# Edge attention of a four-layer graph network on one core: two gather passes against one pass with a running softmax

**Profiler page.** One profiled execution on the slowest core, in us unless ns is written; L12 is line 12 of the kernel. 1 busy time (PEld: TensorE's weight loads), 2 busy tenths in 40 slices (PEclk: granted clock), 3 DMA queues, 4 the chain that ended last, 5 costly groups with the idle time before them and its releaser, 6 DMA issues.

```text
span 3673.3 us, 52277 instructions
## 1 busy us (share of the span) xinstructions
PE 2826.1 (77%) x10761; PEld 1817.0 (49%) x10762; DVE 2192.5 (60%) x7181; ACT 681.7 (19%) x1768; POOL 1696.0 (46%) x2010
## 2 busy tenths in 40 slices
PE   1067777758978777777688788777777999998998
PEld 0044444446755444443566676632333666445754
DVE  5866666646633888887788888667775000652002
ACT  0012222210023222222100000025552000552000
POOL 0757777765500777777577777400000222002443
PEclk6578888879999888888687867667788999999999
DMA  3034422248811444434333333303332444004886
GB/s 98 32 79 113 111 100 101 100 138 257 257 56 55 107 107 107 107 105 99 77 104 103 103 105 104 58 19 125 124 129 92 145 139 146 1 1 130 278 270 230
DMA packets 317554, 423.42 MB, mean 115 GB/s; under 512 B 182658, under 2 KB 227936, under 8 KB 317062
## 3 DMA queue, kind: packets, MB, share of 16 engines
q0 software_dynamic: 105264, 324.88, 29.5%
q1 hardware_dynamic: 208072, 92.62, 9.4%
q10 hardware_dynamic: 3982, 3.24, 0.3%
HBM read 312.03 MB, written 112.79 MB: 116 GB/s over the span
## 4 chain that ended last, share of the span: by engine, by line
PE 28%; DVE 13%; issue 4%; DMA 4%; POOL 4%; ACT 3%; DVEq 1%; ACTq 0%; POOLq 0%
PE PSA L875 15%; PE PSA L999 5%; POOL G L470 4%; DVE S L1567 3%; PE PSA L1054 2%; DMA G<-tab_v,srci 2%; DVE S L1568 1%; PE PSA L1056 1%; PE PSA L1000 1%; DMA G<-tab_k,srci 1%; DVE acc L1291 1%; ACT L765 1%; DVE work L1495 1%; DVE stats L1296 1%; DMA G<-tab_A 0%
## 5 line engine op out<-in xcount | busy, mean ns | idle before, releaser
L488 POOL DMA_DIRECT2D G<-tab_A x375 | 201.9, 539 | 1086.5 <-PE PSA L875 621.2
L470 POOL DMA_INDIRECT G<-tab_k,srci x448 | 426.3, 952 | 299.5 <-DMA tab_v<-KV 163.2
L451 POOL DMA_INDIRECT tab_m<-G,posi x448 | 438.0, 978 | 175.7 <-issue 106.7
L470 POOL DMA_INDIRECT G<-tab_v,srci x448 | 435.4, 972 | 164.4 <-issue 86.0
L893 PE MATMUL PSA<-ident,oh 128*128 128x128 f32 x896 | 308.2, 344 | 218.4 <-DVE oh L1280 215.0
L999 PE MATMUL PSA<-work,oh 128*128 128x256 f32 x896 | 408.6, 549 | 49.2 <-DVE work L1495 37.3
L629 ACT COPY ohT<-PSA 128x128 f32<-128x128 f32 x896 | 238.4, 266 | 1057.8 <-PE PSA L893 1026.0
L1280 DVE TENSOR_SCALAR oh<-iota_f,dstl 128x128 f32<-128x128 f32 x1344 | 404.3, 302 | 6.8 <-DVE near L1416 4.4
L902 PE MATMUL PSA<-X,ohT 128*128 x896 | 360.0, 495 | 44.2 <-DVE G L1309 22.6
L953 PE MATMUL PSA<-Q,ohT 128*128 x896 | 359.3, 492 | 16.4 <-ACT ohT L629 8.1
L893 PEld LDWEIGHTS PSA<-ident,oh 128*128 128x128 f32 x896 | 146.3, 163 | 441.1 <-DVE oh L1280 414.9
(11 more groups left out here) (325 smaller groups left out, 4054.1 us busy)
## 6 DMA issues: line engine op xcount, KB each, us to landing
G<-tab_A POOLq DMA_DIRECT2D x375, 320.0 KB
tab_A<-G SPq DMA_DIRECT2D x125, 320.0 KB, 2.1
G<-tab_m SPq DMA_DIRECT2D x224, 129.0 KB, 3.2
G<-tab_m POOLq DMA_DIRECT2D x224, 129.0 KB
WT<-tab_m SPq DMA_DIRECT2D x544, 1.0 KB
rec<-tab_rec SPq DMA_DIRECT2D x448, 6.5 KB
tab_m<-G,posi POOLq DMA_INDIRECT x448
G<-tab_k,srci POOLq DMA_INDIRECT x448
```

The costliest lines, as they stand in the source:

```text
L451: pool.indirect_dma_start(tab_m[0:E, :], bass.IndirectOffsetOnAxis(ap=posi[:, t:t + 1], axis=0), G[:, t % GR, :MW], None, bounds_check=E - ...
L470: pool.indirect_dma_start(G[:, t % GR, :p.w], None, p.table, bass.IndirectOffsetOnAxis(ap=srci[:, t:t + 1], axis=0)).then_inc(p.rows[t % G ...
```

**Starting point.**

| what | before |
|---|---|
| median of three runs | 3679.47 us |
| profiled execution, span | 3673.3 us |
| TensorE busy, mean granted clock | 2826.1 us (77%), 0.837 |
| VectorE busy | 2192.5 us (60%) |
| GpSimd busy | 1696.0 us (46%) |
| ScalarE busy | 681.7 us (19%) |
| HBM traffic | 116 GB/s over the span |

**Task.**

```python
q = (nfeat @ Wq.T).reshape(n, HEADS, HEAD_DIM) / SCALING
k = (nfeat @ Wk.T).reshape(n, HEADS, HEAD_DIM)
v = (nfeat @ Wv.T).reshape(n, HEADS, HEAD_DIM)
attn = jnp.einsum('ehd,ehd->eh', k[src], q[dst])
attn = attn + attn_bias
m = jax.ops.segment_max(attn, dst, num_segments=n)
a = jnp.exp(attn - m[dst])
s = jax.ops.segment_sum(a, dst, num_segments=n)
a = a / s[dst]
out = jax.ops.segment_sum(v[src] * a[:, :, None], dst, num_segments=n)
return out.reshape(n, FEAT) @ Wo.T
```

**Change tried.**

- Keys and values of a node stand in one DRAM row of 528 elements (per head 32 numbers and a column that belongs to it; the column beside the values is 1, so that their sum is the softmax's denominator). One indirect DMA per tile fetches both into a ring of 28 tiles, which lies over the tiles of other stages: the node features and the weights beneath it are stored to DRAM before and loaded back after.
- Keys and values are worked on in one loop over pairs of tiles. A pair lies within one block of target nodes, so T becomes 464 (232 pairs, 29 groups). A pair's values are weighed 10 steps after its scores were made.
- The softmax is a running one: after each group of 16 tiles a join of some steps on VectorE, TensorE and ScalarE gives the group's maxima, its shares, and a factor that rescales one row of the sums kept so far. The join over all groups is gone; tables of runs that it needs are made once, between the passes of the first layer.
- ScalarE makes the one-hots (absolute difference, then relu of 1 minus it), two tiles at a time; they are kept for the later sum.
- Products, reductions, weighing and additions take two tiles in one instruction. A pair's sums gather in PSUM, so one addition serves two tiles.
- The send pass goes over 464 tiles; the pass that takes the messages stays at 448.

The core of the diff, most removed lines left out:

```diff
...
+SLOTS_KV = 28
+LAG = 10
...
-    T = -(-(-(-E // P) + NB - 1) // GRP) * GRP
...
+    T = -(-2 * (-(-E // (2 * P)) + NB - 1) // GRP) * GRP
+    TS = -(-(-(-E // P) + NB - 1) // GR) * GR
+    NP = T // 2
+    GROUPS = T // GRP
+    GP = GRP // 2
...
+    HW = DH + 1
+    KW = 2 * H * HW
+    VW = H * HW
...
+    tab_kv = nc.dram_tensor("tab_kv", (NB * P, KW), F32, kind="Internal").ap()
+    tab_x = nc.dram_tensor("tab_x", (P, NB * D), F32, kind="Internal").ap()
...
+        arena = sb("arena", [P, NG_ROWS + 2 * NWT * P + NB * D])
+        X = arena[:, NG_ROWS + 2 * NWT * P:]
+        kvr = arena[:, 0:SLOTS_KV * KW].rearrange("p (u j n) -> p u j n", j=2, n=KW)
+        FIRST_WT = NG_ROWS // KW
+        FIRST_X = (NG_ROWS + 2 * NWT * P) // KW
...
-            def gathers(p, ready, count):
-                pool.wait_ge(ready, count)
-                for t in range(T):
-                    pool.wait_ge(p.used, t + 1 + AHEAD - GR)
-                    pool.indirect_dma_start(G[:, t % GR, :p.w], None, p.table,
-                                            bass.IndirectOffsetOnAxis(ap=srci[:, t:t + 1], axis=0)
-                                            ).then_inc(p.rows[t % GR], 16)
-            gathers(pk, tabs, 16 * 2 * NB)
-            gathers(pv, tabs, 16 * 2 * NB)
...
+            pool.wait_ge(s_("n1_a"), NB)
+            pool.memset(acc[:, :], 0.0).then_inc(s_("acc_0"), 1)
...
+            pool.wait_ge(tabs, 16 * NB)
+            for t in range(T):
+                slot = t % SLOTS_KV
+                if t == FIRST_WT:
+                    pool.wait_ge(s_("wt_out"), 16)
+                    pool.wait_ge(s_("wo_kept"), 2)
+                if t == FIRST_X:
+                    pool.wait_ge(s_("x_out"), 16)
+                if t >= SLOTS_KV:
+                    pool.wait_ge(s_("a_weigh"), (t - SLOTS_KV) // 2 + 1)
+                pool.indirect_dma_start(arena[:, slot * KW:(slot + 1) * KW], None, tab_kv,
+                                        bass.IndirectOffsetOnAxis(ap=srci[:, t:t + 1], axis=0)
+                                        ).then_inc(kv_in[slot // 2], 16)
+            pool.wait_ge(s_("a_add"), NP)
...
+            with sp.Fori(0, NB) as b:
+                sp.wait_ge(s_("n1_kv"), b + 1)
+                sp.dma_start(tab_kv[ds(b * P, P), :], KV[:, :]).then_inc(tabs, 16)
+            sp.wait_ge(s_("n1_x"), 1)
+            sp.dma_start(tab_x[:, X_CUT:], X[:, X_CUT:]).then_inc(s_("x_tail"), 16)
+            sp.dma_start(tab_x[:, 0:X_CUT], X[:, 0:X_CUT]).then_inc(s_("x_out"), 16)
...
+            sp.wait_ge(s_("a_weigh"), NP - GP)
+            sp.dma_start(X[:, 0:X_CUT], tab_x[:, 0:X_CUT]).then_inc(s_("x_back"), 16)
+            joined_to(sp, "F", GROUPS)
+            sp.dma_start(X[:, X_CUT:], tab_x[:, X_CUT:]).then_inc(s_("x_back"), 16)
+            sp.wait_ge(s_("a_weigh"), NP)
+            sp.dma_start(arena[:, NG_ROWS:NG_ROWS + 2 * NWT * P], tab_wt).then_inc(s_("wt_back"), 16)
...
+                act.copy(KV[:, :].rearrange("p (h d) -> p h d", d=HW)[:, :, 0:DH],
...
+            def pair_onehots(u):
+                if u >= OHR:
+                    act.wait_ge(s_("a_sum"), u - OHR + 1)
+                for j in range(2):
+                    act.activation(tabs_[:, u % 2, j], iota_f[:, 0:P], ACT.Abs, bias=dstl[:, 2 * u + j:2 * u + j + 1],
+                                   scale=-1.0).then_inc(s_("a_abs"), 1)
+                act.wait_ge(s_("a_abs"), 2 * u + 2)
+                act.activation(ohr[:, u % OHR], tabs_[:, u % 2], ACT.Relu, bias=ones[:, 0:1], scale=-1.0
+                               ).then_inc(s_("a_oh"), 1)
+            def pair_turned(u):
+                act.wait_ge(s_("a_turn"), u + 1)
+                if u >= 4:
+                    act.wait_ge(s_("a_pick"), u - 3)
+                act.copy(ohTr[:, u % 4], PS[u % 2][:, 0:2 * P]).then_inc(s_("a_ohT"), 1)
...
+                joined_to(act, "diff", g + 1)
+                if g > 0:
+                    joined_to(act, "eT", g)
+                act.activation(es[:, :], sT[:, :], ACT.Exp).then_inc(j_sem["e"], 1)
...
+            act.wait_ge(s_("x_tail"), 16)
+            for s in range(-3, NP + LAG + 2):
+                g, r = s // GP - 1, s % GP
+                joined = 0 <= g < GROUPS
+                if s + 1 >= 0 and s + 1 < NP:
+                    pair_turned(s + 1)
+                if s + 3 < NP:
+                    pair_onehots(s + 3)
+                if r == 3 and 0 <= g + 1 < GROUPS:
+                    nodes_in(g + 1)
+                if r == 5 and 0 <= g + 1 < GROUPS:
+                    nodes_out(g + 1)
+                if 0 <= s - LAG < NP:
+                    pair_tail(s - LAG)
+                if joined and r == 1:
+                    factors(g)
+                    exponentials(g)
+                    shares_out(g)
+                if joined and r == 2:
+                    rescale_out(g)
...
+                pe.matmul(PS[2][0:H, 0:T], ident[:, 0:1].to_broadcast([P, H]), dstc, start=True, stop=True)
+                pe.matmul(PS[3][0:H, 0:T], ident[:, P - 1:P].to_broadcast([P, H]), dstc, start=True, stop=True
+                          ).then_inc(s_("p_ends"), 1)
+                pe.wait_ge(s_("p_row"), 1)
+                pe.matmul(PS[0][0:H, 0:T], ones[0:1, 0:H], prod_row, start=True, stop=True).then_inc(s_("p_ends"), 1)
+                pe.wait_ge(s_("p_done"), 1)
...
+            def pair_turn(u):
+                pe.wait_ge(s_("a_oh"), u + 1)
+                if u > 1:
+                    pe.wait_ge(s_("a_ohT"), u - 1)
+                pe.transpose(PS[u % 2][:, 0:P], ohr[:, u % OHR, 0], ident[:, :])
+                pe.transpose(PS[u % 2][:, P:2 * P], ohr[:, u % OHR, 1], ident[:, :]).then_inc(s_("a_turn"), 1)
+            def pair_pick(u):
+                tile = tiles.at(2 * u, 2 * u % U)
+                pe.wait_ge(s_("a_ohT"), u + 1)
+                if u > 1:
+                    pe.wait_ge(s_("a_prod"), u - 1)
+                qs = Q[:, ds(tile * D, D)]
+                pe.matmul(PS[2 + u % 2][:, 0:D], ohTr[:, u % 4, 0:P], qs, start=True, stop=True)
+                pe.matmul(PS[2 + u % 2][:, D:2 * D], ohTr[:, u % 4, P:2 * P], qs, start=True, stop=True
+                          ).then_inc(s_("a_pick"), 1)
+            def pair_sum(v):
+                pe.wait_ge(s_("a_weigh"), v + 1)
+                pe.wait_ge(s_("a_tail"), v + 1)
+                if v > 1:
+                    pe.wait_ge(s_("a_add"), v - 1)
+                ps = PS[4 + v % 2][:, 0:WW]
+                pe.matmul(ps, ohr[:, v % OHR, 0], sums_in[:, v % 2, 0], start=True, stop=False)
+                pe.matmul(ps, ohr[:, v % OHR, 1], sums_in[:, v % 2, 1], start=False, stop=True
+                          ).then_inc(s_("a_sum"), 1)
...
+            def ends_by_head(g):
+                joined_to(pe, "D", g + 1)
+                if g > 0:
+                    joined_to(pe, "Fs", g)
+                pe.matmul(PS[7][0:H, 0:2 * GRP], HM[:, :], Dm[:, :, :].rearrange("p a t -> p (a t)"),
+                          start=True, stop=True).then_inc(j_sem["J"], 1)
+            def carries_out(g):
+                joined_to(pe, "gap", g + 1)
+                pe.matmul(PS[7][:, 0:2 * GRP], HMT[:, :], cy[:, :, :].rearrange("p a t -> p (a t)"),
+                          start=True, stop=True).then_inc(j_sem["far"], 1)
             def turn_shares(g):
+                joined_to(pe, "e", g + 1)
+                pe.transpose(PS[7][:, 0:P], es[:, :], ident[:, :]).then_inc(j_sem["eT"], 1)
+            def rescale(g):
+                joined_to(pe, "share", g + 1)
+                joined_to(pe, "rF", g + 1)
+                pe.matmul(PS[7][:, 0:H], ohn[:, :], rF[:, :], start=True, stop=True).then_inc(j_sem["F"], 1)
+            for s in range(-2, NP + LAG):
+                g, r = s // GP - 1, s % GP
+                joined = 0 <= g < GROUPS
+                if s + 2 < NP:
+                    pair_turn(s + 2)
+                if s + 1 >= 0 and s + 1 < NP:
+                    pair_pick(s + 1)
+                if r == 4 and 0 <= g + 1 < GROUPS:
+                    turn_nodes(g + 1)
+                if joined and r == 0:
...
+            link(dve.tensor_scalar(prod_row, bs_row[0], 2.0 * P, None, ALU.mult))
+            dve.sem_inc(s_("p_row"), 1)
+            dve.wait_ge(s_("p_ends"), 2)
...
+            dve.sem_inc(s_("p_done"), 1)
...
+            def pair_product(u):
+                dve.wait_ge(s_("a_pick"), u + 1)
+                if u > 1:
+                    dve.wait_ge(s_("a_red"), u - 1)
+                dve.wait_ge(kv_in[u % OHR], kv_base[u % OHR] + 32 * (u // OHR + 1))
+                dve.tensor_tensor(prod[:, u % 2, :].rearrange("p (j h d) -> p j h d", j=2, h=H),
+                                  kvr[:, u % OHR, :, 0:VW].rearrange("p j (h d) -> p j h d", d=HW)[:, :, :, 0:DH],
+                                  PS[2 + u % 2].rearrange("p (j h d) -> p j h d", j=2, h=H), ALU.mult
+                                  ).then_inc(s_("a_prod"), 1)
```

(205 more changed lines are left out.)

384 lines of the change are left out of this document (144 added, 240 removed).

**Predicted.** GpSimd's gathers were taken to pace both old passes, and VectorE the new loop: 925 us, 250 us less. With 45 us of added costs, 3679 - 250 + 45 = 3474 us; predicted 3470 us, 3360 to 3600 us in 8 cases of 10.

**After the run.** The kernel now needs 9.0% less time.

The changed kernel takes 3348.02 us (median of four runs, 3339.59 to 3349.52) against 3678.72 us before: a ratio of 0.9098 with a 95% interval of 0.9084 to 0.9112. That is 331 us less. Forecast were 209 us less, 3470 us, and the range ended at 3360 us: the direction was right, the size was too small.

A forecast was written before the change was run, and what follows sets the result against it.

The forecast's parts named there:

- A row of twice the length costs GpSimd no more: Gathers on GpSimd: 464 at an unchanged 1.27 us each are 590 us, even with rows twice as long.
- VectorE sets the pace: New attention loop: with the gathers halved, VectorE bounds it, at 2.6 us a pair with gaps and 31.5 us a group.
- VectorE's work for a group, eight pairs of tiles and one join: New attention loop: 21 us for eight pairs plus 7 us for the join's small VectorE instructions, in each of 29 groups.
- 21 us for the pairs: VectorE in the loop: eight pairs of a group at 2.6 us each, gaps included.
- 7 us for the join: VectorE at each group's join: some twenty small added instructions, estimated at 7 us.
- gaps between VectorE's instructions: VectorE in a pair: 0.65 us each for product, reduction and weighing, 0.44 us for addition; 2.4 us, with gaps 2.6 us.
- The 11 us for filling and emptying: Start and end of the loop: 29 groups take 914 us, with filling and emptying 925 us.
- The stalls at the joins, 3.5 us a group: Each group's join: VectorE waits about 3.5 us for TensorE, which itself stands still waiting for VectorE's maxima.
- TensorE's work per tile falls only a little: TensorE in the loop: little slack, from 883 us of busy time in both passes before.
- The 16 more tiles of the send pass: Send pass: at 573 us over 448 tiles before, 16 more tiles cost about 20 us.
- The tables of runs and the storing of the node features: Outside the loop: some 17 small dependent steps for the tables, about 17 us; storing features before the loop, about 8 us.
- The feared way to a slower kernel: Join handoffs exposed at 29 groups: 41 us a group, loop 1200 us, time near 3750 us; chance of slower 0.10.

**Why the prediction had the direction and missed the size.**

**The main cause of the gain is the halved number of gathers.** Before, both passes ran at GpSimd's pace, 1.27 us a tile for some 0.95 us of gather and 0.30 us beside it, 448 tiles twice. After, 464 gathers at 1.25 us need 580 us, the loop takes 816 us instead of 1175, and GpSimd waits 266 us for others. With two gathers a tile put back, and everything else of the change kept, the loop took 1204 us and the kernel 3732.81 us, 54 us more than the 3678.72 us of the kernel before. Halving alone could not have given all of it: VectorE was busy for 958 us of the 1175 us before, so with its old work some 217 of the 359 us were to be had at most. Its smaller work (685 us) was needed as well. No run halves the gathers and leaves VectorE its old work, so how the gain divides between the two stays open.

**"A row of twice the length costs GpSimd no more": right.** The mean is 945 ns at 2112 bytes a row, 952 ns at 1024 bytes.

**"VectorE sets the pace": only partly right.** A pair's own work takes VectorE 2.28 us, but a cycle between TensorE and ScalarE took 2.66 us: a sum frees a slot of the one-hots' ring, ScalarE refills it for 1.2 us, and a small copy queued behind that is what the next sum waits for. With that copy put ahead in ScalarE's queue the kernel took 3307.45 us, 41 us less; with the copy done twice 3371.45 us, 23 us more; with the one-hots made by VectorE, which was then busy 77 us more, 3350.11 us, no difference. The prediction did not see this cycle. It cost time and so worked against the measured gain; it doesn't explain why the time was below the forecast.

**The step that failed is VectorE's work for a group, eight pairs of tiles and one join: it was put at 28 us and took 24.4 us.** With its waits a group was put at 31.5 us and took 28.1 us. Two terms were too large, 21 us for the pairs and 7 us for the join. The prediction added gaps between VectorE's instructions, 2.4 us of durations to 2.6 us a pair. In the trace they overlap instead. A pair of the changed kernel, VectorE alone:

```profile
1501.37 0.68 DVE L1549 TENSOR_TENSOR gru<-arena,PSA 128x512 f32<-128x512 f32 x1
1502.08 0.69 DVE L1559 TENSOR_REDUCE arena<-gru 128x16 f32<-128x512 f32 x1
1502.68 0.70 DVE L1651 TENSOR_TENSOR work<-arena,Y 128x528 f32<-128x528 f32 x1
1503.30 0.44 DVE L1671 TENSOR_TENSOR acc<-acc,PSA 128x280 f32 x1
1503.65 0.45 DVE L1584 TENSOR_TENSOR KV<-iota_f,rec 128x256 f32<-128x256 f32 x1
```

The four durations sum to 2.51 us, above the forecast's 2.4; from the first start to the start of what follows it is 2.28 us, below its 2.6. The kernel before showed it as well:

```profile
1346.06 0.42 DVE L1387 TENSOR_TENSOR gru<-G,PSA 128x256 f32<-128x256 f32 x1
1346.40 0.41 DVE L1392 TENSOR_REDUCE S<-gru 128x8 f32<-128x256 f32 x1
1346.73 0.28 DVE L1280 TENSOR_SCALAR oh<-iota_f,dstl 128x128 f32<-128x128 f32 x1
```

0.34 us from start to start at a duration of 0.42 us. At 0.32 us a pair and 232 pairs this is 74 us, and 80 us against the 21 us a group to which the forecast had rounded its pairs. The join was estimated at 7 us of VectorE's time a group. The loop less VectorE's waits, 816 - 109 us, is 24.4 us a group; less eight pairs at 2.28 us, 6.1 us are left for the join, as a remainder: 0.9 us less in 29 groups, 25 us. The 11 us for filling and emptying were about right, as VectorE waited 11.9 us for the loop's first gathers. So the pairs and the join, with 4 us less of other waits, make up the 109 us between the forecast loop of 925 us and the measured 816 us, rounding aside.

**The stalls at the joins, 3.5 us a group: right in sum, partly by luck.** VectorE's waits of 109 us are 3.4 us a group without the 11.9 us for gathers. But its waits for TensorE at the joins are only some 2.4 us a group: 37.7 us in all for the transposed scores and some 31 us for the queries after the join, mostly one wait a group. Of the rest 14 us are short waits for queries in ordinary pairs, which the prediction did not have; they are gone where the small copy stands ahead of the one-hots.

**"TensorE's work per tile falls only a little": not so.** It was busy for 883 us in the two passes before and for 625 us in the loop, at a granted clock of 0.92 instead of 0.85 and 0.74 and with fewer matmul records (2581 instead of 3215). No term of the sum rested on it.

**The costs beside the loop.** The 16 more tiles of the send pass were put at 20 us and cost 20.9 us. The tables of runs and the storing of the node features were put at 25 us, and the stretch that holds both grew by 12.8 us; the tables took about 9 us of it where 17 us were put. These 12 us are most of the 17 us by which the sum of 3474 us misses beside the loop.

**The feared way to a slower kernel, joins that stall three engines at each group, did not come.** A group would have had to take 41 us; it took 28.1 us. VectorE fills most of each handoff at a join with the work of other pairs, so that only the transposed scores (37.7 us in the loop) and the queries after the rescaling (up to 1.5 us each time) stand out.

**What to carry to other kernels.**

Where one engine pays the same price for a transfer whatever its size (here 945 ns at 2112 bytes a row and 952 ns at 1024), halve the transfers first, see whether the next engine's work fits into the new time, and take that engine's pace from start to start in a timeline, not from durations plus guessed gaps. Where a ring is refilled by one in-order engine, look at what stands behind the refill in that engine's queue: if the consumer that frees the ring also waits for it, the two make a cycle that no busy share shows, and here one swapped order opened it. An engine that is freed of work may give nothing back if the new place puts that work into such a cycle: the one-hots cost VectorE as little as ScalarE here (3350.11 us, one run, and 3348.02 us).

**What the runs showed of the hardware.**

VectorE's recorded durations overlap: instructions of 512 columns last 0.68 to 0.70 us and follow each other at 0.60 to 0.72 us, the 0.72 us where one reads what the other wrote. The Trainium skill, page "VectorE: DVE Perf Modes", section on the TRN2 errata, gives (N+151)/0.96 ns for one fp32 tensor_tensor add and 691 ns as measured at 512 columns. The products here agree within about 1%: 684 ns at 512 columns, and 700 ns at 528, where the formula gives 707.

TensorE did the same 2581 matmul records in 773 us of busy time at a mean granted clock of 0.78 in the loop with two gathers a tile, where it waited for the weighed values, and in 625 us at 0.92 in the loop of the changed kernel. The passes before, which the gathers paced too, had 0.85 and 0.74.

The Trainium skill, page "Perfetto Trace Analysis", section "Optimization Strategy", says that the same gap repeating on the engine that should be saturated can mean too few buffers. The trace has such a gap, though on ScalarE, which is busy for only half of the loop (407 of 816 us): 1.05 us of idle time stood ahead of its one-hots pair after pair, and the trace names as its end the sum that frees the ring's slot. A larger ring was not tried, so whether buffers were too few is not shown; the order in ScalarE's queue alone gave 41 us.
